# Attention scores as one float32r product over rows split into two 12-bit parts, with shifts by half entries and a lead of 8 slots

## The chip, the cores and the metric

The kernel runs on one core of a Trainium2 chip. The metric is the time of one execution on the device in microseconds (us). Below, PE is TensorE, DVE VectorE, ACT ScalarE, POOL GpSimd and SP SyncE, which here only issues transfers. Each engine works through its own list of instructions in order; semaphores join the lists.

## The reference

```python
def attention(target, source, mask, Wq, bq, Wk, bk, Wv, bv):   # (8,128,256), (8,128,256), (8,1,256)
    q = einsum('oc,bct->bot', Wq, target) + bq[None, :, None]  # k and v alike, from source
    dot = einsum('bhdt,bhds->bhts', q, k) / sqrt(8)            # 16 heads of 8 channels
    m = mask[:, :, :, None] * mask[:, :, None, :]
    dot = m * dot - (1.0 - m) * 1e6
    return einsum('bhts,bhds->bhdt', softmax(dot) * m, v)
x = x + tanh(g_xattn[0]) * attention(layernorm(x), ctx, mask, mask, ...)
x = x + tanh(g_ffn[0]) * ffn(layernorm(x))       # 256 -> 1024, silu, 1024 -> 256;
                                                 # inputs rounded to 8 bits a row, weights to -1, 0, 1
```

There are 8 entries (the b above), 128 channels and 256 positions; each of the 16 heads has a 256x256 matrix of scores for each entry.

## The kernel before

The attention is cut into 64 **slots**, slot s being heads 2(s mod 8) and 2(s mod 8)+1 of entry s div 8. A **pair** is two entries, 16 slots. In slot s PE does, in this order:

- the *exp scores* of slot s (`exp_scores`, L797), keys on the partitions, into one of two halves of `ps_exp`. ACT exponentiates them into `probs` (L459);
- side by side with them the *max scores* of slot s+AHEAD (`max_scores`, L788), queries on the partitions, into the three banks of `ps_max`. DVE takes the row maxima, negated, into `nmx` (L601, two per slot);
- `attend` (L815), `probs` times `v_aug` into `ps_pv`;
- what `events(s)` names: projections of a later pair, the feed-forward steps of an earlier entry (`y_turn`, `up`, `h_turn`, `down` and so on at slots 8b+10 to 8b+20), shifts.

All three kinds of bank are handed out in the order of the program (`take_exp`, `take_vec`), so a step of the feed-forward chain that waits for POOL, ACT or DVE holds up the scores behind it.

A score is one product of 32 rows. For each pair, `q4` and `k4` have for heads h with the same h mod 4 a group of 32 partitions: 8 rows of q or k, a mask row, a shift row, the rest zero. The shift row of q4 times the ones in k4 takes the row maximum off in the exp scores. The rows are put there by DMAs that SP issues: `fixed` (L206, L207, L209), `qk_to_rows` (L217, four for k, four for q of a pair, 64 KB each) and `shift_rows` (L222, one per entry, waited for by `exp_bank` at each entry's first slot). POOL first clears the pair's rows, and multiplies q and k by the mask (L326). Rows of the first pair are written without DMA, by eight projections with padded weights.

## Time and profile before

| | |
|---|---|
| three runs | 278.73 us median (278.72 to 279.9) |
| profiled execution, its span | 278.76 us |
| start, up to the first exp scores of slot 0 | 0 to 64.66 us |
| slots 0 to 63 | 64.66 to 245.97 us |
| feed-forward of the last entries and the stores | 245.97 to 278.76 us |

The whole time is the span of one program on one core. Windows below give for each stretch its length; then busy us (and instructions) of PE matmuls, PE weight loads, DVE, ACT and POOL; then the granted TensorE clock (1.00 is the upper level, 0.50 the lower), the busy share of the 16 DMA engines and what they moved in GB/s. In timelines the bracket is the idle time ahead of an instruction and what ended it. SPq is SP's queue: there the time is that of issuing the transfers, not of moving them.

### The profile page before, as it was taken

The page shows a single profiled execution, that of the slowest core. Times are in us where ns is not written, and L with a number is a line of the kernel's source. Part 1 is how long each engine was busy: PE and PEld are TensorE (multiplying, and loading weights), DVE is VectorE, ACT ScalarE, POOL GpSimd, SP SyncE. Part 2 cuts the span into 40 slices and gives each one's busy share as a digit, 9 for nine tenths or more (in the row PEclk, how much of TensorE's full clock was granted, in tenths as well). Part 3 has the DMA queues.
Part 4 walks back from the last instruction along what each step waited for, and adds up shares of the span by engine and source line. Part 5 has one row for each costly group of instructions (what it writes and reads, how often), then busy time and mean ns, then how long its engine had stood idle before and what let it go on. Part 6 is the DMA issues. An engine that isn't in the chain of part 4 may idle for free.

```text
span 278.8 us, 4807 instructions
## 1 busy us (share of the span) xinstructions
PE 207.9 (75%) x1900; PEld 116.0 (42%) x1908; DVE 138.3 (50%) x255; ACT 113.8 (41%) x136; POOL 99.7 (36%) x154
## 2 busy tenths in 40 slices
PE   0397789677878977785798879879869989945304
PEld 0144464344455543543354436445535535515102
DVE  3223553345457575776737577666766322232130
ACT  0133002551574546444454635536454566531011
POOL 4029992600004522556263232223413403512530
PEclk9998555555799999999989979988997999995555
DMA  4990000200000050010005000000000020000000
GB/s 132 320 344 1 0 15 24 54 16 0 2 2 5 21 59 2 0 18 1 2 19 61 1 2 0 5 0 2 6 0 2 23 76 0 21 0 0 19 0 19
DMA packets 7744, 8.89 MB, mean 32 GB/s; under 512 B 1544, under 2 KB 6296, under 8 KB 7720
## 3 DMA queue, kind: packets, MB, share of 16 engines
q1 hardware_dynamic: 4828, 5.91, 8.5%
q10 hardware_dynamic: 2896, 2.69, 2.8%
q8 instruction: 15, 0.25, 0.4%
q14 instruction: 5, 0.04, 0.1%
HBM read 5.65 MB, written 1.05 MB: 24 GB/s over the span
## 4 chain that ended last, share of the span: by engine, by line
PE 61%; DVE 17%; ACT 6%; POOL 6%; issue 5%; DMA 3%; ACTq 1%; POOLq 0%; DVEq 0%
PE ps_exp L797 23%; PE ps_max L788 10%; DVE nmx L601 8%; PE ps_pv L815 7%; DVE hb L646 3%; PE ps_max L826 3%; PE ps_max L873 3%; PE ps_exp L857 3%; DMA bias<-in_L_xattn_bq 3%; ACT probs L459 2%; PE ps_exp L865 2%; PE ps_max L702 2%; PE ps_exp L700 2%; PE ps_exp L720 2%; PE ps_exp L698 1%
## 5 line engine op out<-in xcount | busy, mean ns | idle before, releaser
L601 DVE TENSOR_REDUCE nmx<-ps_max 128x2 f32<-128x512 f32 x128 | 82.5, 687 | 70.8 <-PE ps_max L788 70.3
L459 ACT ACTIVATE probs<-ps_exp 128x1024 f32<-128x1024 f32 x64 | 65.6, 1025 | 74.3 <-PE ps_exp L797 74.3
L797 PE MATMUL ps_exp<-q,k 32*128 32x256 f32 x512 | 78.8, 427 | 21.3 <-DVE hb L646 10.6
L788 PE MATMUL ps_max<-k,q 32*128 32x256 f32 x512 | 89.1, 473 | 6.3 <-DVE nmx L601 6.3
L797 PEld LDWEIGHTS ps_exp<-q,k 32*128 32x128 f32 x512 | 48.5, 199 | 45.3 <-issue 24.9
L788 PEld LDWEIGHTS ps_max<-k,q 32*128 32x128 f32 x512 | 53.4, 222 | 16.5 <-DVE nmx L601 9.9
L815 PE MATMUL ps_pv<-probs,v_aug 128*32 128x256 f32 x512 | 43.0, 410 | 0.0
L259 POOL TENSOR_SCALAR rstd<-mv 128x1 f32<-128x1 f32 (+1 forms) x12 | 2.7, 229 | 71.1 <-DVE mv L520 37.1
L815 PEld LDWEIGHTS ps_pv<-probs,v_aug 128*32 128x32 f32 x512 | 10.4, 110 | 22.4 <-issue 21.8
L646 DVE SCALAR_TENSOR_TENSOR hb<-hb,ps_exp 128x1024 f32<-128x1024 f32 x8 | 9.7, 1215 | 18.7 <-ACT hb L497 18.7
L353 POOL TENSOR_SCALAR hs<-hs,ys 128x1 f32<-128x1 f32 x8 | 2.4, 300 | 45.9 <-DVE hs L649 45.9
L865 PE MATMUL ps_exp<-ident,hq 128*128 128x128 f16 x64 | 5.7, 241 | 12.7 <-POOL hq L358 12.1
L501 ACT ACTIVATE hT<-ps_exp 128x1024 bf16<-128x1024 f16 x8 | 8.2, 1024 | 13.9 <-PE ps_exp L865 13.7
L326 POOL TENSOR_TENSOR qk<-qk,mask_b 128x512 f32<-128x512 f32 x6 | 7.6, 1272 | 10.8 <-ACT qk L425 10.8
L865 PEld LDWEIGHTS ps_exp<-ident,hq 128*128 128x128 f16 x64 | 4.3, 107 | 16.8 <-issue 15.4
L497 ACT ACTIVATE hb<-ps_exp,ys 128x1024 f32<-128x1024 f32 x8 | 8.9, 1115 | 5.6 <-PE ps_exp L857 5.6
L425 ACT ACTIVATE qk<-ps_exp,bias 128x512 f32<-128x512 f32 x3 | 2.1, 688 | 22.0 <-PE ps_exp L700 22.0
L873 PE MATMUL ps_max<-w2T,hT 128*128 128x256 bf16 x64 | 10.1, 310 | 1.2 <-ACT hT L501 1.2
L622 DVE RECIPROCAL rec<-ps_max 128x32 f32<-128x32 f32 x8 | 2.9, 358 | 15.8 <-PE ps_max L826 15.8
L332 POOL TENSOR_SCALAR y<-x_sb,mv,rstd 128x256 f32<-128x256 f32 x8 | 9.9, 1243 | 0.9
L649 DVE TENSOR_REDUCE hs<-hb 128x1 f32<-128x1024 f32 x8 | 9.8, 1220 | 0.3
L655 DVE SCALAR_TENSOR_TENSOR x_sb<-ps_max,hs,x_sb 128x256 f32<-128x256 f32 x8 | 3.9, 484 | 12.1 <-PE ps_max L873 12.1
(119 smaller groups left out, 237.4 us busy)
## 6 DMA issues: line engine op xcount, KB each, us to landing
w_nat<-in_L_ffn_W ACTq DMA_DIRECT2D x2, 1024.0 KB, 10.4
out<-x_sb SPq DMA_DIRECT2D x8, 128.0 KB, 1.8
mask_b<-in_mask_Bx1x_fk SPq DMA_DIRECT2D x1, 768.0 KB, 7.4
k<-qk SPq DMA_DIRECT2D x12, 64.0 KB
q<-qk SPq DMA_DIRECT2D x12, 64.0 KB
c_sb<-in_ctx ACTq DMA_DIRECT2D x2, 256.0 KB, 6.3
x_sb<-in_x SPq DMA_DIRECT2D x2, 256.0 KB, 4.5
x_sb<-in_x SPq DMA_DIRECT2D x1, 512.0 KB, 8.4
```

The lines of the kernel that those rows point to most:

```text
L332: nc.gpsimd.tensor_scalar(y[:], x_sb[:, b, :], mv2[:, 0:1], rstd2[:], ALU.subtract, ALU.mult).then_inc(S["y_ready"], 1)
L459: nc.scalar.activation(probs[:, s % PROBS, :], ps_exp[:, exp_at[("exp", s)] % 2, :], ACT.Exp).then_inc(S["exp_done"], 1)
L497: nc.scalar.activation(hb[:], bank, ACT.Tanh, scale=ys[:, i, 3:4]).then_inc(S["tanh_done"], 1)
L601: nc.vector.tensor_reduce(nmx[:, b % 2, :, h % 4 * QH + h // 4], ps_max[:, at % VEC, :].rearrange("t (c s) -> t c s", c=2), AX_X, ALU.max, ...
L646: nc.vector.scalar_tensor_tensor(out=hb[:], in0=hb[:], scalar=1.0, in1=ps_exp[:, at % 2, :], op0=ALU.add, op1=ALU.mult).then_inc(S["up_out ...
L649: nc.vector.tensor_reduce(hs[:, b, 0:1], hb[:], AX_X, ALU.max, apply_absolute_value=True).then_inc(S["h_max"], 1)
L788: ins = nc.tensor.matmul(bank[:, c * T:(c + 1) * T], at_rows(q4, b, h)[:, c * 128:(c + 1) * 128], at_rows(k4, b, h), start=True, stop=True)
L797: ins = nc.tensor.matmul(bank[:, o:o + T], at_rows(k4, b, h)[:, c * 128:(c + 1) * 128], at_rows(q4, b, h), start=True, stop=True)
L815: ins = nc.tensor.matmul(ps_pv[32 * j:32 * j + 32, 0:T], v_aug[:, b // 2 % 2, v0:v0 + 32], probs[:, g % PROBS, o:o + T], start=(half == 0 ...
L826: ins = nc.tensor.matmul(bank[:, i * O_COLS:(i + 1) * O_COLS], pv_sb[:, f, c * 128:(c + 1) * 128], sel[:], start=True, stop=True)
L865: ins = nc.tensor.transpose(bank[:, 64 * c:64 * (c + 1)].bitcast(F16), hq[:, c * 128:(c + 1) * 128], ident16[:])
L873: ins = nc.tensor.matmul(bank[:, 0:T], hT[:, c * 128:(c + 1) * 128], w2T[:, c, :], start=(c == 0), stop=(c == FC - 1))
```

## The change

`q4` and `k4` become float32r. (A float32 product stands in the trace of before as two records: L797 has 512 of them for 256 instructions.) q and k are each split on POOL into a high and a low part of 12 bits (`split_qk`), and a row group holds 24 rows: high, high, low of q against high, low, high of k. The eight rows behind them (from `FIX_ROW`) hold three mask rows and the row maximum, split in two as well. So a unit now takes 12 copies of 64 KB for k and 12 for q (`unit_rows`, L243), and eight copies of fixed rows of 64 KB (`fix_rows`, L260), where it took four, four and three before.

The row maxima go out by half entries, four slots: `split_max` on POOL at slot 4i-4, a transpose on PE and a copy on ACT at slot 4i-3, then two DMAs on SP (L266). `exp_bank` waits for both at every fourth slot. AHEAD is 8 where it was 13, and the pairs' events move: k and q of pair p are projected at slots 16p-18 and 16p-17 where it was 16p-23 and 16p-22. The first pair is now two units of one entry each, whose rows also come by DMA at the start, in part from ACT's queue.

Besides, the mask is multiplied into x and ctx, biases are added by a product of three rows (`brow` with `qfix`), v is projected into `ps_exp` and copied by ACT where DVE and POOL handled it, the feed-forward weights are rounded on POOL instead of ACT, and LayerNorm's output is x*rstd+shift.

```diff
-    AHEAD = 13
+    AHEAD = 8
     QH = H // 4
-    MASK_ROW = HD
-    SHIFT_ROW = HD + 1
+    FIX_ROW = 3 * HD
+    SHIFT_HI = FIX_ROW + 3
+    SHIFT_LO = FIX_ROW + 4
+    FIX = 32 - FIX_ROW
...
+    UNITS = [(0, 1), (1, 1)] + [(2 * p, 2) for p in range(1, PAIRS)]
+    LATE = range(2, len(UNITS))
...
-        q4 = sb("q4", [128, PAIRS, QH, 2 * T], F32)
-        k4 = sb("k4", [128, PAIRS, QH, 2 * T], F32)
+        q4 = sb("q4", [128, PAIRS, QH, 2 * T], F32R)
+        k4 = sb("k4", [128, PAIRS, QH, 2 * T], F32R)
         qk = sb("qk", [128, 2, 2 * T], F32)
-        mrow = sb("mrow", [4, B * T], F32)
-        one_t = sb("one_t", [4, 2 * T], F32)
-        mflat = sb("mflat", [16, 128], F32)
+        parts = sb("parts", [128, 2, 2, 2 * T], F32R)
...
-        PAIR_EVENTS = {"clear": -16, "stats": -14, "xn": -12, "k": -10, "q": -9, "rows": -8}
-        V_AT = 8
-        ENTRY_EVENTS = {"shift": 9 - AHEAD, "att": 10, "back": 11,
-                        "y": 12, "y_max": 13, "y_quant": 13, "y_turn": 14, "up": 15, "h": 16, "h_quant": 16, "h_turn": 18,
-                        "down": 20}
-        W_EVENTS = {"w_total": -5, "w_round": -3, "w_clip": 0, "w_turn1": 2, "w_turn2": 3}
+        ld_x = [sem(f"x_in{n}") for n in range(3)]
+        ld_c = [sem(f"ctx_in{n}") for n in range(3)]
+        ld_m = [sem(f"mask_in{n}") for n in range(3)]
+        qk_rows = [sem(f"qk_rows_in{n}") for n in range(len(UNITS))]
+        k_rows0 = [sem(f"k_rows_first{n}") for n in range(2)]
+        q_rows0 = [sem(f"q_rows_first{n}") for n in range(2)]
+        fix_in0 = [sem(f"fix_rows_first{n}") for n in range(2)]
+        fix_in = sem("fix_rows_in")
+
+        UNIT_EVENTS = {"stats": -14, "xm": -13, "cm": -12, "k": -10, "q": -9}
+        V_AT = 5
+        ENTRY_EVENTS = {"att": 10, "back": 11, "y": 12, "y_max": 13, "y_quant": 13, "y_turn": 14, "up": 15, "h": 16,
+                        "h_quant": 16, "h_turn": 18, "down": 20}
+        W_EVENTS = {"w_sum": -5, "w_total": -3, "w_scale": -2, "w_round": -1, "w_clip": 1, "w_turn1": 3, "w_turn2": 5}
         LAST = HP * (B - 1) + 21
 
         def events(s):
             use = [(w, 0) for w, at in W_EVENTS.items() if s == at]
-            use += [(w, p) for p in range(1, PAIRS) for w, at in PAIR_EVENTS.items() if s == 16 * p - AHEAD + at]
+            use += [(w, n) for n in LATE for w, at in UNIT_EVENTS.items() if s == HP * UNITS[n][0] - AHEAD + at]
             use += [("v", p) for p in range(PAIRS) if s == 16 * p - V_AT]
+            use += [("split", i) for i in range(2 * B) if s == 4 * i + 4 - AHEAD]
+            use += [("shift", i) for i in range(2 * B) if s == 4 * i + 5 - AHEAD]
             return use + [(w, b) for b in range(B) for w, at in ENTRY_EVENTS.items() if s == HP * b + at]
...
+        PARTS = {"q": (0, 0, 1), "k": (0, 1, 0)}
+
+        def part_rows(what, n, j, i):
+            p, cols = unit_cols(n)
+            rows = k4 if what == "k" else q4
+            return (rows[32 * j + HD * i:32 * j + HD * (i + 1), p, :, cols].bitcast(F32),
+                    parts[32 * j:32 * j + 32, "qk".index(what), PARTS[what][i], cols].bitcast(F32))
+
+        def first_fix(what, j):
+            rows, of = (k4, kfix) if what == "k" else (q4, qfix)
+            return (rows[32 * j + FIX_ROW:32 * j + 32, 0, :, :].bitcast(F32),
+                    of[:, 0, :].bitcast(F32).unsqueeze(1).to_broadcast([FIX, QH, 2 * T]))
+
+        def rest_fix(what, j, p):
+            rows, of = (k4, kfix) if what == "k" else (q4, qfix)
+            return (rows[32 * j + FIX_ROW:32 * j + 32, p, :, :].bitcast(F32),
+                    of[:, p % 2, :].bitcast(F32).unsqueeze(1).to_broadcast([FIX, QH, 2 * T]))
...
-            def fixed(p):
-
-                sp.wait_ge(S["rows_clear"], p)
-                sp.wait_ge(S["mrow_ready"], 1)
-                every = [4, QH, 2 * T]
-                of = mask[2 * p:2 * p + 2].rearrange("b o t -> o (b t)").unsqueeze(1)
-                sp.dma_start(q4[MASK_ROW::32, p, :, :], of.to_broadcast(every)).then_inc(fixed_rows[p], 16)
-                sp.dma_start(k4[MASK_ROW::32, p, :, :],
-                             mrow[:, p * 2 * T:(p + 1) * 2 * T].unsqueeze(1).to_broadcast(every)).then_inc(fixed_rows[p], 16)
-                sp.dma_start(k4[SHIFT_ROW::32, p, :, :], one_t[:].unsqueeze(1).to_broadcast(every)).then_inc(fixed_rows[p], 16)
-
-            def qk_to_rows(p):
-
-                sp.wait_ge(S["rows_clear"], p)
-                for o, rows in ((1, k4), (0, q4)):
-                    sp.wait_ge(S["qk_ready"], 2 * p - o)
-                    for j in range(4):
-                        sp.dma_start(rows[32 * j:32 * j + HD, p, :, :], qk[32 * j:32 * j + 32, o, :]).then_inc(qk_rows[p], 16)
-
-            def shift_rows(b):
-                sp.wait_ge(S["mix_out"], mix_at[("shift", b)] + 1)
-                dst = q4[SHIFT_ROW::32, b // 2, :, (b % 2) * T:(b % 2 + 1) * T]
-                sp.dma_start(dst, negm[:]).then_inc(S["shift_in"], 16)
...
+            def unit_rows(what, n):
+                for j in range(4):
+                    for i in range(3):
+                        sp.dma_start(*part_rows(what, n, j, i)).then_inc(qk_rows[n], 16)
+
+            sp.wait_ge(S["first_hi"], 4)
+            sp.wait_ge(S["first_lo"], 4)
+            unit_rows("k", 1)
+            unit_rows("q", 1)
+            load_x(2, B, ld_x[2])
+            load_mask(2, B, ld_m[2])
+
+            def late_rows(what, n):
+                sp.wait_ge(S["split_qk"], 2 * (n - 2) + (2 if what == "q" else 1))
+                unit_rows(what, n)
+
+            def fix_rows(p):
+                sp.wait_ge(S["fix_rest"], 2 * p)
+                for j in range(4):
+                    for what in "kq":
+                        sp.dma_start(*rest_fix(what, j, p)).then_inc(fix_in, 16)
+
+            def shift_rows(i):
+                b, e = i // 2, i % 2
+                sp.wait_ge(S["mix_out"], mix_at[("shift", i)] + 1)
+                for half, row in ((0, SHIFT_HI), (1, SHIFT_LO)):
+                    sp.dma_start(q4[row::32, b // 2, 2 * e:2 * e + 2, (b % 2) * T:(b % 2 + 1) * T].bitcast(F32),
+                                 negm[HP * half:HP * (half + 1), :].bitcast(F32)).then_inc(S["shift_in"], 16)
 
             for s in range(-AHEAD, SLOTS):
                 for what, n in events(s):
-                    if what == "clear":
-                        fixed(n)
-                    if what == "rows":
-                        qk_to_rows(n)
+                    if what in ("k", "q"):
+                        late_rows(what, n)
+                        if what == "k":
+                            fix_rows(UNITS[n][0] // 2)
                     if what == "shift":
                         shift_rows(n)
...
+            def fixed(of, col, p, at, done):
+
+                t, to = fix_t[:, col, :], of[:, p % 2, :]
+                m = mask_b[0:FIX, 2 * p:2 * p + 2, :].rearrange("p b t -> p (b t)") if p else m8[:]
+                link(nc.gpsimd.tensor_scalar(t, m, fix_by[:, col:col + 1], fix_by[:, 2:3] if col else 0.0,
+                                             ALU.mult, ALU.add))
+                link(nc.gpsimd.tensor_copy(to, t))
+                link(nc.gpsimd.tensor_scalar(to, to.bitcast(F32), ident[0:FIX, at:at + 1], 0.0, ALU.mult, ALU.add))
+                nc.gpsimd.tensor_tensor(to, to.bitcast(F32), t, ALU.subtract).then_inc(done, 1)
+
+            def late_fixed(p):
+                if p == 2:
+                    for half in range(2):
+                        pool.wait_ge(fix_in0[half], 16 * 4)
+                    pool.wait_ge(S["first_ready"], len(FIRST))
+                if p == 3:
+                    pool.wait_ge(fix_in, 16 * 8)
+                if p >= 2:
+                    pool.wait_ge(S["mix_out"], mix_at[("v", p - 2)] + 1)
+                fixed(qfix, 0, p, 2, S["fix_rest"])
+                fixed(kfix, 1, p, 1, S["fix_rest"])
...
+            def split_qk(what, n):
                 o = "qk".index(what)
-                pool.wait_ge(S["mix_out"], mix_at[(what, p)] + 1)
-                nc.gpsimd.tensor_tensor(qk[:, o, :], qk[:, o, :], mask_b[:, 2 * p:2 * p + 2, :].rearrange("p b t -> p (b t)"),
-                                        ALU.mult).then_inc(S["qk_ready"], 1)
+                pool.wait_ge(S["mix_out"], mix_at[(what, n)] + 1)
+                if n == 2:
+                    pool.wait_ge(qk_rows[1], 16 * 24)
+                    for half in range(2):
+                        pool.wait_ge(k_rows0[half], 16 * 6)
+                        pool.wait_ge(q_rows0[half], 16 * 6)
+                else:
+                    pool.wait_ge(qk_rows[n - 1], 16 * 24)
+                link(nc.gpsimd.tensor_copy(parts[:, o, 0, :], qk[:, o, :]))
+                nc.gpsimd.tensor_tensor(parts[:, o, 1, :], qk[:, o, :], parts[:, o, 0, :].bitcast(F32),
+                                        ALU.subtract).then_inc(S["split_qk"], 1)
+
+            def split_max(i):
+                b, e = i // 2, i % 2
+                pool.wait_ge(S["vec_out"], vec_at[("max", 2 * (HP * b + 4 * e + 3) + 1)] + 1)
+                if i >= 2:
+                    pool.wait_ge(S["exp_full"], exp_at[("shift", i - 2)] + 1)
+                of = nmx[:, b % 2, :, HP * e:HP * (e + 1)]
+                link(nc.gpsimd.tensor_copy(nsp[:, e, :, 0, :].bitcast(F32R), of))
+                nc.gpsimd.tensor_tensor(nsp[:, e, :, 1, :], of, nsp[:, e, :, 0, :], ALU.subtract).then_inc(S["split_max"], 1)
...
+                    if what == "cm":
+                        mask_ctx(UNITS[i][0], 2, S["cm_ready"])
+                        late_fixed(UNITS[i][0] // 2)
                     if what in ("k", "q"):
-                        mask_qk(what, i)
-                    if what == "v":
-                        mask_v(i)
+                        split_qk(what, i)
+                    if what == "split":
+                        split_max(i)
...
             def exp_bank(g):
-                if g % HP == 0:
-                    pe.wait_ge(S["shift_in"], 16 * (g // HP + 1))
+                if g % 4 == 0:
+                    pe.wait_ge(S["shift_in"], 32 * (g // 4 + 1))
                 return take_exp(("exp", g))
 
             def max_scores(bank, g, hh, c):
```

On SP's queue, around the third pair's rows, this stood before (L206 to L209 are `fixed`, L217 `qk_to_rows`, L222 `shift_rows`):

```order
L206 DMA q<-in_mask_Bx1x_fk 4x4x512
L207 DMA k<-mrow 4x4x512
L209 DMA k<-one_t 4x4x512
L222 DMA q<-negm 4x4x256
L217 DMA k<-qk 8x4x512 x4
L217 DMA q<-qk 8x4x512 x4
L222 DMA q<-negm 4x4x256
```

and this stands there now, once for each of the three later pairs (L266 is `shift_rows`, two DMAs for each shift: first the shift of slots 0, 16 or 32, at the end that of slots 4, 20 or 36):

```order
L266 DMA q<-negm 4x2x256 [waits mix_out]
L266 DMA q<-negm 4x2x256
L243 DMA k<-parts 8x4x512 [waits split_qk]
L243 DMA k<-parts 8x4x512 x11
L260 DMA k<-kfix 8x4x512 [waits fix_rest]
L260 DMA q<-qfix 8x4x512
L243 DMA q<-parts 8x4x512 [waits split_qk]
L243 DMA q<-parts 8x4x512 x11
L266 DMA q<-negm 4x2x256 [waits mix_out]
L266 DMA q<-negm 4x2x256
```

(of the eight fixed copies, L260, the first two are shown). Eight copies with three fixed ones well ahead of them became 32 in one piece, and the shift of slots 4, 20 or 36 stands directly behind them.

At the program's start SP issued all loads before anything else:

```order
L191 DMA wqkv<-in_L_xattn_Wv 128x128
L192 DMA x_sb<-in_x 128x2x256
L193 DMA mrow<-in_mask_Bx1x_fk 4x2048
L187 DMA mask_b<-in_mask_Bx1x_fk 128x1536
L195 DMA x_sb<-in_x 128x4x256
L197 DMA c_sb<-in_ctx 128x2x256 x2
L206 DMA q<-in_mask_Bx1x_fk 4x4x512
```

and now the load of entries 2 to 7 of x stands behind the row copies of the first two units:

```order
L227 DMA k<-kfix 8x4x512
L227 DMA q<-qfix 8x4x512
L222 DMA k<-parts 8x4x256 x6
L243 DMA k<-parts 8x4x256 x12
L243 DMA q<-parts 8x4x256 x12
L207 DMA x_sb<-in_x 128x6x256
L210 DMA mask_b<-in_mask_Bx1x_fk 128x1536
L266 DMA q<-negm 4x2x256 x2
```

(eight fixed copies, L227, and twelve of L222 in all; the repeats are cut here). That load, and with it what POOL makes of x, moved behind 36 row copies and eight fixed ones.

On POOL this stands now between the loaded x and the second pair's first split (L380 and L383 make `xm`, L310 masks ctx, L335 to L339 are `fixed`, L395 `split_qk`, L405 `split_max`):

```order
L380 TENSOR_SCALAR xm<-x_sb,rstd,shift_x 128x256 x2
L383 TENSOR_TENSOR xm<-xm,mask_b 128x512
L310 TENSOR_TENSOR c_sb<-c_sb,mask_b 128x512
L335 TENSOR_SCALAR fix_t<-mask_b,fix_by 8x512
L337 CAST qfix<-fix_t 8x512
L338 TENSOR_SCALAR qfix<-qfix,ident 8x512
L339 TENSOR_TENSOR qfix<-qfix,fix_t 8x512
L405 CAST nsp<-nmx 128x2x8
L406 TENSOR_TENSOR nsp<-nmx,nsp 128x2x8
L395 CAST parts<-qk 128x512
L396 TENSOR_TENSOR parts<-qk,parts 128x512
```

(L335 to L339 come a second time, for `kfix`). Before, two passes of L319 over x and one of L326 stood there.

## Rows read from the trace of the kernel before

**Rows 1.** Windows by stage; the columns are those of the table above.

```profile
0.00:64.66 64.66, 44.55 (x142) 23.69 (x143) 24.89 (x60) 15.05 (x17) 31.65 (x41) 0.70 0.31 98
64.66:245.97 181.31, 152.25 (x1695) 85.48 (x1703) 105.12 (x183) 93.83 (x113) 59.30 (x96) 0.94 0.07 13
```

**Rows 2.** Timeline of slot 14: start, us, engine, line, operation, idle before.

```profile
103.65 0.48 PE L797 MATMUL ps_exp<-q,k 32*128 32x256 f32 x2 [0.35 <-DVE nmx L601]
103.94 0.41 PE L797 MATMUL ps_exp<-q,k 32*128 32x256 f32 x2
104.16 0.41 PE L797 MATMUL ps_exp<-q,k 32*128 32x256 f32 x2
104.73 0.64 PE L815 MATMUL ps_pv<-probs,v_aug 128*32 128x256 f32 x8
104.86 1.29 DVE L601 TENSOR_REDUCE nmx<-ps_max 128x2 f32<-128x512 f32 x2 [0.44 <-PE ps_max L788]
```

**Rows 3.** Timeline of slots 14 to 17: the feed-forward chain's operations.

```profile
105.52 0.48 POOL L345 TENSOR_SCALAR yq<-y,ys 128x256 f16<-128x256 f32 x1
106.14 0.27 PE L848 MATMUL ps_exp<-ident,yq 128*128 128x128 f16 x2 [0.77 <-POOL yq L345]
106.34 0.48 PE L797 MATMUL ps_exp<-q,k 32*128 32x256 f32 x2
109.06 1.11 ACT L497 ACTIVATE hb<-ps_exp,ys 128x1024 f32<-128x1024 f32 x1 [0.52 <-PE ps_exp L857]
112.65 0.48 PE L797 MATMUL ps_exp<-q,k 32*128 32x256 f32 x2 [1.98 <-DVE hb L646]
```

**Rows 4.** Lines with their shapes kept apart: count, busy and mean ns, idle.

```profile
L797 PEld LDWEIGHTS ps_exp<-q,k 32*128 32x128 f32 x512 | 48.5, 199 | 45.3 <-issue 24.9 <-DVE hb L646 12.9 <-ACT probs L459 4.1
L326 POOL TENSOR_TENSOR qk<-qk,mask_b 128x512 f32<-128x512 f32 x6 | 7.6, 1272 | 10.8 <-ACT qk L425 10.8
L319 POOL TENSOR_SCALAR xn<-x_sb,mv,rstd 128x256 f32<-128x256 f32 x6 | 7.4, 1233 | 0.2
L425 ACT ACTIVATE qk<-ps_exp,bias 128x512 f32<-128x512 f32 x3 | 2.1, 688 | 22.0 <-PE ps_exp L700 22.0
L283 POOL TENSOR_SCALAR mrow<-mrow 4x2048 f32<-4x2048 f32 x1 | 1.9, 1890 | 0.1
```

**Rows 5.** Timeline of SP's queue: issue time and us of the third pair's rows.

```profile
94.88 2.88 SPq L217 DMA_DIRECT2D k<-qk  x4
97.80 2.81 SPq L217 DMA_DIRECT2D q<-qk  x4
101.82 0.56 SPq L222 DMA_DIRECT2D q<-negm  x1
```

**Rows 6.** Windows of 1 us over those copies; last two columns DMA share, GB/s.

```profile
96.00:97.00 1.00, 1.00 (x19) 0.84 (x18) 0.66 (x2) 0.15 (x1) 0.77 (x1) 1.00 0.26 96
100.00:101.00 1.00, 1.00 (x21) 0.26 (x14) 0.62 (x2) 0.49 (x1) 0.62 (x2) 1.00 0.50 64
104.00:105.00 1.00, 1.00 (x24) 0.55 (x16) 0.56 (x3) 0.25 (x2) 0.40 (x2) 1.00 0.16 13
```

**Rows 7.** Page, part 6: DMA issues, count, KB each, us to landing.

```profile
x_sb<-in_x SPq DMA_DIRECT2D x2, 256.0 KB, 4.5
out<-x_sb SPq DMA_DIRECT2D x8, 128.0 KB, 1.8
```

**Rows 8.** Timeline of PE: the first exp scores of slots 4, 20, 31, 36.

```profile
77.84 0.48 PE L797 MATMUL ps_exp<-q,k 32*128 32x256 f32 x2
120.80 0.48 PE L797 MATMUL ps_exp<-q,k 32*128 32x256 f32 x2 [0.65 <-DVE nmx L601]
156.14 0.48 PE L797 MATMUL ps_exp<-q,k 32*128 32x256 f32 x2
171.50 0.48 PE L797 MATMUL ps_exp<-q,k 32*128 32x256 f32 x2 [0.65 <-DVE nmx L601]
```

**Rows 9.** Timeline of PE in slot 1, at the lower clock.

```profile
72.67 1.08 PE L815 MATMUL ps_pv<-probs,v_aug 128*32 128x256 f32 x8
```

More of the change, by code:

```diff
@@ L8 @@
 F16 = mybir.dt.float16
+F32R = mybir.dt.float32r
 ALU = mybir.AluOpType
@@ new lines, in _, with first_k_rows, first_fix_rows @@
+            sp.dma_start(wqkv[:, 0, :], Wq).then_inc(S["ld_wq"], 16)
+            load_mask(0, 1, ld_m[0])
+            load_x(1, 2, ld_x[1])
+            load_mask(1, 2, ld_m[1])
+            sp.dma_start(mflat[:], mask.rearrange("b o (c s) -> (b o c) s", s=128)).then_inc(S["ld_mflat"], 16)
+            def first_k_rows(i, half):
+                for j in (2 * half, 2 * half + 1):
+                    sp.dma_start(*part_rows("k", 0, j, i)).then_inc(k_rows0[half], 16)
+            def first_fix_rows(half):
+                for j in (2 * half, 2 * half + 1):
+                    for what in "kq":
+                        sp.dma_start(*first_fix(what, j)).then_inc(fix_in0[half], 16)
@@ new lines, in _ @@
+            sp.wait_ge(S["fix0"], 2)
+            first_fix_rows(0)
+            sp.wait_ge(S["first_hi"], 1)
+            first_k_rows(0, 0)
+            first_k_rows(2, 0)
+            sp.wait_ge(S["first_lo"], 1)
+            first_k_rows(1, 0)
+            first_fix_rows(1)
+            for i in range(3):
+                first_k_rows(i, 1)
+            def unit_rows(what, n):
+                for j in range(4):
+                    for i in range(3):
+                        sp.dma_start(*part_rows(what, n, j, i)).then_inc(qk_rows[n], 16)
@@ new lines, in _ @@
+            sp.wait_ge(S["first_hi"], 4)
[10 more added lines that the diff above has]
+                for j in range(4):
+                    for what in "kq":
+                        sp.dma_start(*rest_fix(what, j, p)).then_inc(fix_in, 16)
@@ new lines, in first_hi, with first_q_rows @@
+            def first_hi(n):
+                what, b = FIRST[n]
+                act.wait_ge(S["first_ready"], n + 1)
+                nc.scalar.activation(parts[:, "qk".index(what), 0, b * T:(b + 1) * T], first_bank[what, b],
+                                     ACT.Copy).then_inc(S["first_hi"], 1)
+            def first_q_rows(i, half):
+                for j in (2 * half, 2 * half + 1):
+                    act.dma_start(*part_rows("q", 0, j, i)).then_inc(q_rows0[half], 16)
+            copy_turned("k")
@@ L398, in _ @@
+            for i in range(3):
+                first_q_rows(i, 1)
+            first_hi(2)
+            first_hi(3)
+            act.dma_start(w_nat[0].rearrange("p (c d) -> p c d", c=FC),
+                          W1.rearrange("(c p) d -> p c d", p=128)).then_inc(S["ld_w1"], 16)
+            act.dma_start(w_nat[1].rearrange("p (a f) -> p a f", a=DC),
+                          W2.rearrange("(a p) f -> p a f", p=128)).then_inc(S["ld_w2"], 16)
+            load_ctx(2, B, ld_c[2])
             for o, g in ((0, g_xattn), (1, g_ffn)):
@@ L595, in row_max @@
+            unit_stats(0)
+            first_q_fix()
+            bias_rows()
+            first_normalise(0)
+            unit_stats(1)
+            first_lo(0)
+            first_normalise(1)
+            for i in range(1, 4):
+                first_lo(i)
             def row_max(g, hh):
```

517 lines of the change are left out of this document (250 added, 267 removed).

## The prediction

> **What bounds the kernel now.** I first cut the span into its stages by windows. The 64 slots take 181.3 us of the 278.76, 2.83 us each; PE is busy for 152 of them, DVE for 105, ACT for 94, POOL for 59, and the transfers have a share of 0.07 [rows 1]. The profiled span is the median run's time (278.73) within 0.03 us, so I make the sum against 278.8. A measurement of this kernel can tell about 0.5% (1.4 us) from no change.
>
> Then the timeline of one slot. In slot 14 the scores start at 103.65, when DVE has given a bank back; four steps of 0.22 us follow, DVE starts its two row maxima at 104.86 and attend fills the rest of PE [rows 2]. The first maximum ends half of 1.29 us later, at 105.5, and the next scores could start soon after: a ring of about 2.05 us. They start at 106.34 instead, since `y_turn` ahead of them waits for POOL's `yq` until 106.14, and slot 17 waits for `hb` (ACT, then DVE) until 112.65 [rows 3]. So about four slots in eight are paced by the ring of scores and maxima, and the other four by the feed-forward chain, on which faster scores do nothing. Averages hide this: PE is 84% busy, but much of that is covered.
>
> Last, SP's queue, since the change multiplies what stands there. Eight copies take 2.88 and 2.81 us to issue, 0.71 us each, the small shift behind them 0.56 us [rows 5]. The transfers move 96 GB/s in their first us (from about 96.1, 1.2 us after the first issue), 64 GB/s in the middle, and end at about 104.2 [rows 6]. That is 8.1 us for 8 copies of 64 KB: 1.02 us each, slower than the issue.
>
> **Part 1, the scores.** Four steps a slot before. Now the max scores of slot s+8 use the same two row groups as the exp scores of slot s (8 slots are 16 heads, a multiple of 4; 13 slots are 26), so two products at a time run side by side where four did. With one pass for two, it is four steps again: at best 0.11 us each (half of 0.22), at worst 0.20, the time of one weight load [rows 2, 4]. I take 0.15: 0.07 x 4 = 0.28 us less per slot where the ring paces, in 4 slots of 8: 1.1 us per entry. For the 32 such slots that is 9 us, with bounds of 3 and 14.
>
> At this place the Trainium skill speaks against the change: "TensorE: Matmul & The Clock Gate", Part 3, says that a weight load overlaps products in flight only where its row group differs. By that a step here would be a load and a product one after the other; no row of before can show it, since there four groups alternate. It is the fourth rival below.
>
> **Part 2, the start.** POOL now makes the fixed rows before the first copy: the first mask and x land at about 6 us (4.5 us for such a load [rows 7], issued at about 1.5), then the ctx mask (0.64, half of L326), the statistics (about 1) and four passes for `kfix` (0.47 by L283, twice about 0.8 between L283 and L326, 1.27 by L326: 3.3) [rows 4]. So copies start at about 11. SP issues 36 row copies and 8 fixed ones, 36 x 0.71 + 8 x 0.56 = 30 us [rows 5], and only then, at 41, the load of x for entries 2 to 7. That lands 4.5 us or more later [rows 7]: 46. Behind it stand statistics (3), `xm` (2 x 1.23 + 1.27), the ctx mask (1.27), two sets of fixed rows (2 x 3.3), a split of maxima (1): 15.6 us of POOL, 62 [rows 4]. PE's shift, maxima and k projection take 3, ACT's copy 0.69, POOL's split 1.27 + 0.96 (the cast as twice 0.48 [rows 3]): the second pair's k rows can be issued at about 67, 62 to 72. The first exp scores come at about 65, as before (64.66 [rows 1]). So nothing is lost up to there; the price is that the copies come late.
>
> **Part 3, the queue.** This is the large term. Behind the k and q rows of each later pair SP has the shift of the next four slots, which `exp_bank` waits for. From the split of k, the time L until that shift has landed is bounded from both sides. Issue alone: 24 x 0.71 + 8 x 0.56 + 2 x 0.56 = 22.6, and 1.8 for the landing [rows 5, 7]: 24. Landing at the measured rate: 1.2 + 32 x 1.02 + 2 = 36 [rows 6]. The copies now go to four bands of eight rows in each group instead of one, so part may run at the early rate of 96 GB/s (0.68 us each, 22 us for 32): I take L = 31, between the two.
>
> In "SBUF — State Buffer", section "Door 1: The DMA port swizzle", the Trainium skill says that eight neighbouring partitions reach two of the 16 ports. The 64 GB/s of one band [rows 6] agrees with it in kind; by two ports for every copy L would stay at the landing bound.
>
> - Slot 4: 67 + 31 = 98, against 77.84 before [rows 8].
> - Slot 4 to the k event behind slot 14: before 106.34 - 77.84 = 28.5 [rows 3, 8]. Now plus 3 (POOL holds the third pair's fixed rows, 6.6 us, partly in the way of `yq`, and twice as many shifts; less 1.3 for part 1 and the q projection that moved behind): 31.5. Then 0.69 + 2.2 + 31 until slot 20: 98 + 65.4 = 163.4, against 120.80. Five slots and 14.5 us were there to cover it.
> - Slots 20 to 31: 156.14 - 120.80 = 35.3 [rows 8], now 35; again 33.9: slot 36 at 232.3, against 171.50.
> - From slot 36 to the end: 278.76 - 171.50 = 107.3 [rows 8], less 2 to 3 for part 1 (the later half of it is paced by the same chain): 105.
>
> Sum: 232.3 + 105 = **337 us**. Three stalls of about 20 us carry it; behind each the scores, attend, ACT and DVE wait, since PE is in order. What moved from ACT to POOL (rounding the weights) and from POOL and DVE to ACT (v) lies inside the first stall and I cost it at nothing; if that stall were gone, the rounding, twice 2048 columns at 1.9 us (L283), would add up to 3.8 [rows 4].
>
> With L = 24 the same sum is 337 - 21 = 316; with L = 36, 352; the start's 5 us move it by 5.
>
> **Rivals.**
> 1. The copies are cheap: if SP's copies go out and land within the 11.6 us that five slots leave (14.5 less 2.9), 0.35 us each, no stall is left. Then 278.8 - 9 and 1 or 2 lost at the weights: 271; with steps of 0.11, 266. It ends on the other side: three stalls must add up to less than 9, which is L below 14.6 or 0.43 us per copy. Against it: 0.71 us of issue in both groups of copies [rows 5]. Chance 0.11.
> 2. The stall is partly given back: while PE waits, POOL, ACT and DVE finish the chain, and the eight slots behind each stall run at the ring, 2.0 instead of 2.83: 3 x 8 x 0.8 = 19 less, 318; with L = 24, 297. For it: the chain is what holds four slots of eight [rows 3]. Against it: most of the chain's steps are ordered behind slots, so that they stall too. Chance 0.17.
> 3. Float32r isn't one pass: two passes with two groups side by side are 0.43 us a step, 0.86 more per slot in the two thirds of slots where PE paces: 337 + 36 = 373. Nothing of before shows this type. Chance 0.06.
> 4. PE is slower than I say: either loads don't overlap (0.20 + 0.11 a step, 0.16 x 4 more than I took, in 32 slots: 20 us; the page above would have it so), or the clock falls to its lower level in each stall and stays there for a few slots, where attend takes 1.08 for 0.64 [rows 2, 9] and scores twice as long: about 1 us a slot in 18 slots. Each gives about 356. Chance 0.16.
>
> My forecast, the three stalls as summed, has 0.50.
>
> **The numbers.** The likeliest case gives 337, its own range by L and the start is 314 to 354. The range of 296 to 364 takes in rivals 2 and 4 and leaves out 1 and 3 (0.17). Faster: rival 1, 0.11. Same: L near 14.6, 0.02. Slower: 0.87.
>
> **What would show it.** In the trace of the changed kernel: exp scores at slots 4, 20 and 36 with an idle time of 12 to 25 us ended by the transfer into `q`; SP's queue issuing copies without a break in these stretches at 0.6 to 0.8 us each; score steps between 0.11 and 0.20; x's second load issued at about 41. The prediction is wrong if the shift's two DMAs land within 12 us of the split, if the stalls stand elsewhere (POOL's fixed rows before a shift, the first slots), or if score steps are 0.3 or more.

## The result and the profile after

The changed kernel takes 382.98 us (median of 4 runs, 381.56 to 386.13) against 279.31 for the kernel before on the same chip: a ratio of 1.373, 95% interval 1.364 to 1.381. The profiled execution has 384.2 us. The prediction was 337 us with a range of 296 to 364: the sign and the three stalls were right, the time was 47 us short by the profiled execution. Here and below, medians are over all runs of a kernel, while ratios and their intervals leave out the runs in a slower state, more than 1.5% above the fastest run of the same kernel.

Windows of the changed kernel by stage, with the columns of [rows 1]: the start, slots 4 to 14, 20 to 30 and 36 to 47.

```profile
0.00:72.84 72.84, 24.19 (x72) 13.15 (x73) 20.09 (x45) 9.10 (x17) 26.45 (x53) 1.00 0.41 104
103.53:150.72 47.19, 37.37 (x225) 20.57 (x225) 17.53 (x33) 16.58 (x22) 15.61 (x29) 0.50 0.01 2
186.40:232.93 46.53, 35.20 (x238) 18.82 (x240) 20.88 (x38) 17.08 (x23) 19.72 (x38) 0.65 0.01 2
264.55:305.12 40.57, 36.08 (x254) 20.14 (x257) 21.35 (x36) 17.60 (x23) 8.67 (x24) 0.67 0.01 2
```

The slots of before ran at a granted clock of 0.94 [rows 1]; these run at 0.50 to 0.67, although PE is busy for 76 to 89% of them. (The 1.00 of the start is no sign of a fast PE: just behind it, where the clock is still recorded as 1.00, attend takes 1.08 us, at 82.72 below, as it does at the lower level [rows 9].) None of the three later windows holds a stall behind SP's queue.

SP's queue of the changed kernel around the second pair's rows, the counterpart of [rows 5], with x's second load ahead of it (rows in between left out; the last row runs four shifts together, of which the first two DMAs are the ones that slot 4 waits for):

```profile
47.47 0.44 SPq L207 DMA_DIRECT2D x_sb<-in_x  x1
...
73.57 8.57 SPq L243 DMA_DIRECT2D k<-parts  x12
82.19 0.71 SPq L260 DMA_DIRECT2D k<-kfix  x1
...
86.77 1.28 SPq L260 DMA_DIRECT2D q<-qfix  x1
...
90.75 10.15 SPq L243 DMA_DIRECT2D q<-parts  x12
100.94 45.73 SPq L266 DMA_DIRECT2D q<-negm  x8
```

and PE ahead of that stall, then at slot 4, the first that waits for a shift behind those copies, and in a later slot in which the clock was up:

```profile
82.72 1.08 PE L918 MATMUL ps_pv<-probs,v_aug 128*32 128x256 f32 x8
...
103.53 0.58 PE L898 MATMUL ps_exp<-q,k 32*128 32x256 f32 x2 [15.95 <-DMA q<-negm]
103.91 0.42 PE L889 MATMUL ps_max<-k,q 32*128 32x256 f32 x2
104.13 0.41 PE L898 MATMUL ps_exp<-q,k 32*128 32x256 f32 x2
104.68 1.08 PE L918 MATMUL ps_pv<-probs,v_aug 128*32 128x256 f32 x8
...
305.71 0.28 PE L898 MATMUL ps_exp<-q,k 32*128 32x256 f32 x2
305.83 0.28 PE L889 MATMUL ps_max<-k,q 32*128 32x256 f32 x2
306.04 0.64 PE L918 MATMUL ps_pv<-probs,v_aug 128*32 128x256 f32 x8
```

The first fifteen or so copies are issued at about 0.7 us each, the later ones at 0.85 (row copies) to about 1.28 (fixed rows); no row shows what slows SP there. From the first copy to the exp scores of slot 4 it is 30.0 us. The idle times ended by the shift's transfer are 15.95 us here, 14.79 at slot 20 and 13.12 at slot 36. The same rows show the price of the lower clock: exp and max scores alternate on the same two row groups, steps are 0.22 us, and attend takes 1.08; at the upper level the steps are 0.12 and attend 0.64 (attend at both levels as in [rows 2, 9]). Attend takes 1.08 us in all 11 slots of the second window, and 1.04 to 1.08 in 7 slots each of the third and fourth.

A second wait, on POOL, that the prediction had inside its 3 us: the scores of slot 14 stand behind `turn_shift`, the transpose of the split maxima (L943), and that behind POOL.

```profile
135.74 1.27 POOL L310 TENSOR_TENSOR c_sb<-c_sb,mask_b 128x512 f32<-128x512 f32 x1
136.99 0.68 POOL L335 TENSOR_SCALAR fix_t<-mask_b,fix_by 8x512 f32<-8x512 f32 x1
...
142.72 1.25 POOL L339 TENSOR_TENSOR kfix<-kfix,fix_t 8x512 fp32r<-8x512 f32 x1
143.93 0.19 POOL L405 CAST nsp<-nmx 128x16 fp32r<-128x16 f32 x1
...
144.56 0.58 PE L943 MATMUL ps_exp<-ident,nsp 128*16 128x128 f32 x2 [7.86 <-POOL nsp L406]
```

POOL goes through the ctx mask and two sets of fixed rows, 8.2 us in one piece, before it comes to the split of 0.4 us that PE waits for. The same stands at slot 30.

### The profile page after: what moved, and what is told of

Its sections match the earlier page's. It is cut to its first block, busy times and chain, and to the rows that moved or that the text cites. A ratio compares the mean times of both kernels' runs of the same rounds, so it can differ in the third digit from the quotient of the medians.

```text
span 384.2 us, 4136 instructions
## 1 busy us (share of the span) xinstructions
PE 229.7 (60%) x1422; PEld 125.6 (33%) x1430; DVE 138.1 (36%) x247; ACT 113.0 (29%) x148; POOL 117.1 (30%) x239
## 4 chain that ended last, share of the span: by engine, by line
PE 36%; SPq 29%; POOL 14%; DVE 7%; DMA 5%; issue 5%; ACT 2%; POOLq 0%; DVEq 0%; ACTq 0%
SPq L243 18%; PE ps_pv L918 8%; PE ps_exp L898 7%; SPq L260 6%; PE ps_max L889 4%; SPq L222 3%; PE ps_max L976 3%; PE ps_max L928 3%; DVE nmx L691 3%; DMA q<-negm 3%; PE ps_exp L960 2%; PE ps_exp L806 2%; DVE hb L741 2%; SPq L227 2%; PE ps_exp L787 2%
## 5 line engine op out<-in xcount | busy, mean ns | idle before, releaser
L898 PE MATMUL ps_exp<-q,k 32*128 32x256 f32 x256 | 55.3, 442 | 59.1 <-DMA q<-negm 43.9
L889 PE MATMUL ps_max<-k,q 32*128 32x256 f32 x256 | 47.9, 385 | 29.6 <-DMA k<-parts 20.1
L898 PEld LDWEIGHTS ps_exp<-q,k 32*128 32x128 f32 x256 | 34.3, 267 | 84.5 <-DMA q<-negm 44.8
L918 PE MATMUL ps_pv<-probs,v_aug 128*32 128x256 f32 x512 | 61.4, 569 | 0.0
L889 PEld LDWEIGHTS ps_max<-k,q 32*128 32x128 f32 x256 | 36.7, 286 | 31.5 <-issue 21.1
L943 PE MATMUL ps_exp<-ident,nsp 128*16 128x128 f32 x32 | 8.5, 362 | 29.7 <-POOL nsp L406 29.7
L605 ACT ACTIVATE negm<-ps_exp 16x256 fp32r<-16x256 f32 x16 | 5.9, 369 | 39.8 <-PE ps_exp L943 39.1
L405 POOL CAST nsp<-nmx 128x16 fp32r<-128x16 f32 x16 | 3.6, 223 | 44.3 <-DVE nmx L691 44.3
L928 PE MATMUL ps_max<-sel,pv_sb 128*128 128x72 f32 x64 | 15.4, 422 | 0.0
L968 PE MATMUL ps_exp<-ident,hq 128*128 128x128 f16 x64 | 8.2, 308 | 11.6 <-POOL hq L439 11.5
L741 DVE SCALAR_TENSOR_TENSOR hb<-hb,ps_exp 128x1024 f32<-128x1024 f32 x8 | 9.7, 1215 | 14.7 <-ACT hb L615 14.7
L928 PEld LDWEIGHTS ps_max<-sel,pv_sb 128*128 128x128 f32 x64 | 14.6, 333 | 0.8 <-DVE nmx L691 0.8
L976 PE MATMUL ps_max<-w2T,hT 128*128 128x256 bf16 x64 | 14.1, 397 | 1.2 <-ACT hT L619 1.2
L943 PEld LDWEIGHTS ps_exp<-ident,nsp 128*16 128x16 f32 x32 | 1.8, 93 | 38.6 <-issue 32.9
## 6 DMA issues: line engine op xcount, KB each, us to landing
c_sb<-in_ctx ACTq DMA_DIRECT2D x1, 768.0 KB, 14.7
```

The source lines that it names most:

```text
L741: nc.vector.scalar_tensor_tensor(out=hb[:], in0=hb[:], scalar=1.0, in1=ps_exp[:, at % 2, :], op0=ALU.add, op1=ALU.mult).then_inc(S["up_out ...
L889: ins = nc.tensor.matmul(bank[:, c * T:(c + 1) * T], at_rows(q4, b, h)[:, c * 128:(c + 1) * 128], at_rows(k4, b, h), start=True, stop=True)
L898: ins = nc.tensor.matmul(bank[:, o:o + T], at_rows(k4, b, h)[:, c * 128:(c + 1) * 128], at_rows(q4, b, h), start=True, stop=True)
L918: ins = nc.tensor.matmul(ps_pv[32 * j:32 * j + 32, 0:T], v_aug[:, b // 2 % 2, v0:v0 + 32], probs[:, g % PROBS, o:o + T], start=(half == 0 ...
L928: ins = nc.tensor.matmul(bank[:, i * O_COLS:(i + 1) * O_COLS], pv_sb[:, f, c * 128:(c + 1) * 128], sel[:], start=True, stop=True)
L968: ins = nc.tensor.transpose(bank[:, 64 * c:64 * (c + 1)].bitcast(F16), hq[:, c * 128:(c + 1) * 128], ident16[:])
```

## The experiments

The first four runs take the suspected costs one by one: the queue, the float32r product by itself (in the changed kernel undone, in the kernel before put in), and POOL's order.

**Shifts issued by ACT.**

```diff
-                    if what == "shift":
-                        shift_rows(n)
...
+                        act.wait_ge(S["mix_out"], mix_at[("shift", i)] + 1)
+                        for half, row in ((0, SHIFT_HI), (1, SHIFT_LO)):
+                            act.dma_start(q4[row::32, b // 2, ...], negm[...]).then_inc(S["shift_in"], 16)
```

> The two DMAs of each shift are issued by ACT, behind its own copy of the maxima, instead of by SP behind the row copies; nothing else is changed. Queue theory (the shift waits for its turn on SP): the idle times ahead of slots 4, 20 and 36 (15.95, 14.79 and 13.12 us, 43.9 in all) shrink to under 3 us each; a few us come back at slot 8, whose maxima of slot 16 wait for the second pair's rows. 383 - 36 = 347 us (340 to 355). Rival, transfer theory (the 16 DMA engines are taken by the copies whoever issues): the shift still lands with the copies, the idle times stay over 10 us and the time within 8 us of 383.

Measured 353.93 us, ratio 1.281 (1.252 to 1.309). PE at slots 4 and 8:

```profile
88.33 0.39 PE L894 MATMUL ps_exp<-q,k 32*128 32x256 f32 x2 [1.02 <-DMA q<-negm]
...
104.18 0.58 PE L894 MATMUL ps_exp<-q,k 32*128 32x256 f32 x2 [4.67 <-DMA q<-parts]
```

The idle times at slots 4 and 20 shrink to 1.02 and 0.76 us, and none ended by the shift is left at slot 36, though SP issues its fixed rows at the same time (from 81.84 on; ACT the shift at 81.78): the shift waited for its turn on SP, not for the transfer engines. The queue theory holds. Some 8 us of idle time come back as waits for the rows themselves: 4.67 us at slot 8, 1.57 and 2.20 at slots 24 and 40. By the ratios the edit is worth 26 us; the idle time at the three slots had been 44.

**Scores as float32 in the changed kernel.**

```diff
-                ins = nc.tensor.matmul(bank[...], at_rows(q4, b, h)[...], at_rows(k4, b, h), start=True, stop=True)
+                ins = nc.tensor.matmul(bank[...], at_rows(q4, b, h)[...].bitcast(F32), at_rows(k4, b, h).bitcast(F32), start=True, stop=True)
```

> The changed kernel with its scores multiplied as float32 from the same rows (both operands read as float32), so that each score is two records again; rows, copies, events unchanged. Clock theory (one-pass scores leave PE with so little work that the granted clock stays at its lower level): the clock in slots 36 to 47 rises from 0.67 to above 0.85, score steps stay at about 0.21 us, attend takes 0.64 instead of 1.08, and the time falls by 10 to 25 us in spite of twice the passes: 358 to 373. Rival, work theory (the clock fell because of the long stalls and stays there whatever the scores are): clock unchanged, score steps 0.43, 0.86 us more in some 35 slots: 405 to 415.

Measured 491.02 us (473.19 to 499.29; the runs spread too far for a ratio; the profiled execution has 497.1). Both theories missed their times, the rival too, though it was right that the clock would not rise. A window of 100 us within the slots:

```profile
330.00:430.00 100.00, 96.39 (x500) 56.94 (x502) 32.46 (x55) 27.24 (x34) 14.17 (x38) 0.55 0.01 1
```

and the scores and attend of one slot:

```profile
200.25 1.22 PE L898 MATMUL ps_exp<-q,k 32*128 32x256 f32 x4
201.27 1.06 PE L889 MATMUL ps_max<-k,q 32*128 32x256 f32 x4
202.12 1.06 PE L898 MATMUL ps_exp<-q,k 32*128 32x256 f32 x4
...
203.97 1.08 PE L918 MATMUL ps_pv<-probs,v_aug 128*32 128x256 f32 x8
```

PE is busy for 96% of this stretch, where the slots of before have 84% [rows 1], and the clock is 0.55. So neither an idle PE nor the single pass can be all that lowers the clock. A step takes 0.85 us, four times the 0.22 of the one-pass form at the same clock and not twice, as I had it from the two records; that is why the time lies so far above the rival's. One difference from the kernel before that these scores keep is the pairing: a lead of 8 slots puts exp and max scores on the same two row groups, two products side by side, where a lead of 13 had four. The runs with a lead of 9 and of 12 slots below test it.

**Scores as float32r in the kernel before.** Rows rounded once, not split (scores less exact), the mask row of q from ones, POOL's clearing by a product with 0.

```diff
-        q4 = sb("q4", [128, PAIRS, QH, 2 * T], F32)
-        k4 = sb("k4", [128, PAIRS, QH, 2 * T], F32)
+        q4 = sb("q4", [128, PAIRS, QH, 2 * T], F32R)
+        k4 = sb("k4", [128, PAIRS, QH, 2 * T], F32R)
```

> The kernel before with float32r scores alone: its ten rows hold q, k and the maxima rounded to that type once, not split, so scores are less exact; the mask row of q is copied from ones, and POOL clears rows by a product with 0 instead of a fill. Lead 13, four groups side by side, eight copies a pair as before. Clock theory: there are no stalls here, and yet the granted clock of the slots falls from 0.94 to 0.75 or less, and the time does not fall: 280 to 300. Rival, as the prediction had it (one pass saves 3 to 14 us where the ring paces, clock as before): 265 to 276.

Measured 275.3 us, ratio 0.990 (0.969 to 1.010): no difference that these runs can tell. The same kernel once more, with more runs:

> The kernel before with float32r scores again (rows rounded once, not split), in more rounds: whether one pass is worth anything there. From its first runs (275.3 us beside 280.9): 2% faster, 0.975 to 0.99. If its lower clock gives back all that the single pass saves: 0.995 to 1.005.

Measured 274.2 us, ratio 0.982 (0.977 to 0.987): faster by 1.8%. A window over its slots:

```profile
62.00:240.00 178.00, 140.40 (x1258) 71.82 (x1254) 104.45 (x184) 94.62 (x115) 66.63 (x97) 0.75 0.07 13
```

So both theories are half right. One pass saves PE time (140 busy us in the slots for 152 in [rows 1]), and the clock goes from 0.94 to 0.75, with no idle time of PE over 3.3 us in these slots; what is left is 4.6 us by the medians, about half of the 9 us that part 1 had, with the clock of before, for the single pass. What the other changes of this edit, POOL's clearing and the mask row, do to the time was not measured by itself.

**POOL's fixed rows four slots earlier.**

```diff
-        UNIT_EVENTS = {"stats": -14, "xm": -13, "cm": -12, "k": -10, "q": -9}
+        UNIT_EVENTS = {"stats": -14, "xm": -13, "cm": -16, "k": -10, "q": -9}
```

> The changed kernel with POOL's ctx mask and fixed rows of a later pair four slots earlier (event cm at -16 instead of -12), where POOL is idle. POOL theory (slots 14 and 30 wait 8 us for the split of the maxima that stands behind y and 8 us of fixed rows on POOL): slots 14 and 30 take 3 us instead of 10, 383 - 15 = 368 (364 to 373). Rival (POOL is late for another reason, or the wait moves on to the next step): within 5 us of 383.

Measured 371.41 us, ratio 1.323 (1.283 to 1.364), 14 us less by the ratios. Slot 14 comes 2.69 us behind slot 13 where it was 10.6, slot 30 2.12 where it was 10.2; the stalls at slots 20 and 36 grow by 4.4 and 2.1 us, since PE arrives there earlier, and the one at slot 4 by 2.0. The POOL theory holds.

**Lead 9.** The next four runs test the pairing. With 9 slots, 18 heads, exp and max scores of a step fall on different row groups.

```diff
-    AHEAD = 8
+    AHEAD = 9
```

> The changed kernel with a lead of 9 slots instead of 8, nothing else: exp scores and max scores of one step then use different row groups, so four products stand side by side instead of two. Row-group theory: each slot has two steps instead of four, 0.43 us less at the lower clock in some 40 slots paced by PE, the clock itself rises little with one-pass scores: 383 - 17 = 366 us (358 to 373). Rival (the pairing doesn't matter, the three stalls and POOL pace all): above 377.

Measured 351.32 us, ratio 1.257 (1.249 to 1.265): 32 us less by the ratios, twice the expectation. It does not come from the cover that one slot more of lead gives: the idle times ended by the shift are 14.79, 18.16 and 15.49 us, no shorter in sum than before the edit. The clock rises too: slots 36 to 47 take 32.9 us for 40.6.

```profile
241.01:273.95 32.94, 27.31 (x256) 13.70 (x257) 21.05 (x36) 17.60 (x23) 8.60 (x24) 0.82 0.01 3
```

**Lead 9 and float32 scores.** Both edits above.

> Lead of 9 slots and scores multiplied as float32 from the same rows: beside the run with lead 8 and float32 scores (491 us, clock 0.57 and 0.55 in its slots although PE was busy for 89 to 96%) only the pairing differs. Row-group theory (what keeps the upper clock is rows at work side by side, not busy time): four groups side by side bring the clock of the slots back above 0.85, score steps to 0.21, and the time to 350 to 375. Rival (the clock was lost in the stalls and stays low): clock below 0.65, score steps 0.43, 390 to 420.

Measured 362.27 us, ratio 1.299 (1.292 to 1.305), against 491 with lead 8 (473.19 in the fastest run). Slots 36 to 47, and PE behind the stall at slot 36 and in a later slot:

```profile
249.69:285.66 35.97, 31.45 (x352) 17.70 (x353) 21.46 (x36) 17.59 (x23) 8.64 (x24) 0.95 0.01 3
```

```profile
249.69 0.80 PE L898 MATMUL ps_exp<-q,k 32*128 32x256 f32 x2 [12.14 <-DMA q<-negm]
...
251.71 1.08 PE L918 MATMUL ps_pv<-probs,v_aug 128*32 128x256 f32 x8
...
255.32 0.64 PE L918 MATMUL ps_pv<-probs,v_aug 128*32 128x256 f32 x8
...
265.62 0.48 PE L898 MATMUL ps_exp<-q,k 32*128 32x256 f32 x2
265.63 0.48 PE L889 MATMUL ps_max<-k,q 32*128 32x256 f32 x2
265.94 0.38 PE L898 MATMUL ps_exp<-q,k 32*128 32x256 f32 x2
266.70 0.64 PE L918 MATMUL ps_pv<-probs,v_aug 128*32 128x256 f32 x8
```

Exp and max scores start together again, 0.01 us apart, and the clock of these slots is 0.95, directly behind a stall of 12 us. The stall does take the clock down: attend is at 1.08 in slot 36. But in slot 37 it is back at 0.64 and it stays there through slot 47, as it came back one or two slots behind the other two stalls. In the changed kernel it came back only 16, 4 and 1 slots behind the stalls, and fell again in between. So the stalls alone do not keep the clock down, and the row-group theory holds against its rival: the lead is worth at least 110 us with float32 scores, by the fastest runs of the two.

**Three edits together**, with one-pass and with float32 scores (the bitcasts above).

```diff
-    AHEAD = 8
+    AHEAD = 9
...
-        UNIT_EVENTS = {"stats": -14, "xm": -13, "cm": -12, "k": -10, "q": -9}
+        UNIT_EVENTS = {"stats": -14, "xm": -13, "cm": -16, "k": -10, "q": -9}
...
-                        shift_rows(n)
+                            act.dma_start(q4[row::32, b // 2, ...], negm[...]).then_inc(S["shift_in"], 16)
```

> Three edits together on the changed kernel: shifts issued by ACT, fixed rows made four slots earlier, lead 9; scores one-pass as in the change. If the three costs are separate, their savings add: 383 - 29 - 12 - 17 = 325 us (315 to 335). If they hide each other: above 340.

> The same three edits, and scores multiplied as float32. Row-group theory: without stalls and with four groups side by side the clock of the slots is as before the change, above 0.88, and float32 is no slower than one pass at the lower clock: 295 to 320 us, below the one-pass form of it. Rival (one pass is worth more than the clock, as in the kernel before with float32r scores): 10 us or more above the one-pass form.

Measured 330.65 us, ratio 1.187 (1.178 to 1.196), within its range, and 325.0 us, ratio 1.162 (1.156 to 1.169). One by one the edits gave 26, 14 and 32 us by their ratios, 72 in all; together 52: most of the rest comes back as idle time of 7.4 us at slot 7 and 7.1 at slot 23, where PE's program waits for the next pair's rows (the profile names no releaser there; at slot 39 of the run with x early, below, it names the transfer of q's rows). The float32 form is ahead by 6 us, with a clock of 0.91 for the one-pass form's 0.74 over the whole execution, and its slots 36 to 47 read

```profile
207.41:249.27 41.86, 32.09 (x353) 17.77 (x353) 22.24 (x39) 17.51 (x23) 10.41 (x29) 0.92 0.17 39
```

of which 5.24 us are the same wait at slot 39; without it they would take 36.6 us, near the 34.2 between 171.50 [rows 8] and the first scores of slot 48 before the change (205.65). This form missed its range (295 to 320); it has those waits and a start that ends at 80 us.

**Lead 12 in the kernel before.** The pairing alone, with none of the change.

```diff
-    AHEAD = 13
+    AHEAD = 12
```

> The kernel before with one number changed: a lead of 12 slots instead of 13, so that exp scores and max scores of a step use the same row groups and stand two side by side. Scores float32, eight copies a pair, no splits. Row-group theory: steps double in number, the granted clock of the slots falls from 0.94 to below 0.65, and the slots take about 5 us each as in the run with lead 8 and float32: 278 + 64 x 2 = 400 us or more (390 to 460). Rival (a lead of one slot less is only one slot less of cover, and the low clock needs stalls or one-pass scores): 278 to 300.

Measured 370.63 us, ratio 1.307 (1.296 to 1.317).

```profile
60.00:150.00 90.00, 84.30 (x588) 55.66 (x590) 38.67 (x67) 31.23 (x36) 18.64 (x24) 0.75 0.04 8
150.00:250.00 100.00, 93.89 (x631) 57.57 (x630) 43.73 (x73) 34.66 (x42) 24.43 (x41) 0.74 0.03 7
```

Scores at the two levels of the clock, 3 us apart:

```profile
203.71 0.60 PE L788 MATMUL ps_max<-k,q 32*128 32x256 f32 x4
204.14 0.60 PE L797 MATMUL ps_exp<-q,k 32*128 32x256 f32 x4
...
207.15 1.06 PE L788 MATMUL ps_max<-k,q 32*128 32x256 f32 x4
208.00 1.06 PE L797 MATMUL ps_exp<-q,k 32*128 32x256 f32 x4
```

One slot of lead costs 85 us by the ratio. PE is busy for 94% of these windows, so a wait for lost cover is not the cost. The direction is as forecast, the size smaller (390 to 460, and a clock below 0.65, were expected), since the clock swings between its levels (0.75 on the mean, steps of 0.43 and 0.85 us) instead of staying low.

**The start and the copies.** Beside the three edits with float32 scores: x's second load ahead of the first row copies; then k and q three slots earlier as well.

```diff
+            load_x(2, B, ld_x[2])
+            load_mask(2, B, ld_m[2])
             def first_k_rows(i, half):
...
-        UNIT_EVENTS = {"stats": -14, "xm": -13, "cm": -16, "k": -10, "q": -9}
+        UNIT_EVENTS = {"stats": -16, "xm": -15, "cm": -16, "k": -13, "q": -12}
```

> The run with the three edits and float32 scores, and besides the loads of x and the mask for entries 2 to 7 issued by SP ahead of the first units' row copies instead of behind them. Start theory (x arriving at about 53 sets the first exp scores at 80 by way of POOL's fixed rows and xm): the first exp scores come at about 65, the second pair's rows are out 12 us earlier, the wait at slot 7 shrinks: 325 - 16 = 309 us (303 to 315). Rival (the first units' row copies and maxima set the start): above 319.

> As the run before, and k and q of each later pair projected three slots earlier, so that their 32 copies have 13 slots until the maxima that need them. Landing theory (about 31 us from the split to the last row, as at slot 4 of the changed kernel): the waits at slots 23 and 39 (5.0 and 5.2 us idle) go: 10 us less than that run. Rival (the wait moves on to another step of POOL or ACT): under 4 us less.

Measured 316.9 us, ratio 1.132 (1.124 to 1.140), and 319.85 us, ratio 1.143 (1.135 to 1.151). With x early the first exp scores come at 69.89 instead of 80.19; 8 us of the 16 expected arrive at the end, outside the expected range; the wait at slot 23 grows from 5.0 to 9.5 us. With k and q earlier that wait is gone (slot 23 follows slot 22 by 2.70 us), and another takes its place, at slot 9 and, with 9.95 us, at slot 25:

```profile
99.16 1.26 POOL L302 TENSOR_TENSOR c_sb<-c_sb,mask_b 128x512 f32<-128x512 f32 x1
...
106.15 1.25 POOL L331 TENSOR_TENSOR kfix<-kfix,fix_t 8x512 fp32r<-8x512 f32 x1
107.36 0.19 POOL L397 CAST nsp<-nmx 128x16 fp32r<-128x16 f32 x1
107.99 0.59 PE L940 MATMUL ps_exp<-ident,nsp 128*16 128x128 f32 x2 [10.45 <-POOL nsp L398]
```

My event table had put the fixed rows ahead of another split: the POOL wait of slot 14 over again, 10.45 us long. The rival of that run is right.

## Why the prediction was right and wrong

Against the sum, stretch by stretch of the profiled execution:

| stretch | forecast, us | measured, us | difference |
|---|---|---|---|
| to slot 4 | 98 | 103.5 | +5.5 |
| slot 4 to 15 | 31.5 | 47.2 | +15.7 |
| slot 15 to 20 | 33.9 | 35.7 | +1.8 |
| slot 20 to 31 | 35 | 46.5 | +11.5 |
| slot 31 to 36 | 33.9 | 31.6 | -2.3 |
| slot 36 to the end | 105 | 119.7 | +14.7 |

- **The queue (part 3), right, in part by luck.** L, the time from the split of k until the shift has landed, was taken as 31 and is 30.0 at slot 4 and 33.7 and 29.6 at slots 20 and 36 (from the first copy to the exp scores). The run with the shifts on ACT settles that it is the turn on SP. The value was chosen between two bounds, by the rate at which copies might land; but the issue alone takes 27.4 of the 30.0 us (73.57 to 100.94), because SP's pace fell from 0.7 us a copy to 0.85 to 1.28, which the sum of the issue (0.71 and 0.56) did not have. The stalls are 13 to 16 us for the 20 forecast, as PE comes to these slots later.
- **The start (part 2), right in kind, 6.6 us short.** x's second load was issued at 47.47 (41 forecast), since all copies, fixed ones too, took about 0.7 us or more; the k rows went out at 73.57 (67). That nothing is lost up to the first exp scores was wrong: they come at 72.84 (65 forecast), but the stall at slot 4 covers that loss.
- **Part 1, the step that failed.** "It is four steps again: at best 0.11 us each (half of 0.22), at worst 0.20" named the pairing, counted the steps rightly, and kept the clock of before for them; "0.28 us less per slot" rests on that. At the upper level the step is 0.12. But the slots ran at 0.50 to 0.67, and at the lower level a step is 0.22, what it was before the change, so that the saving is gone, while attend takes 1.08 for 0.64 (in 25 of the 34 slots of the three windows). The runs on the kernel before show that each half of the change to the scores lowers the clock by itself, from 0.94 to 0.75 with one pass and to 0.75 with the pairing. Rival 4 had the lower clock, but only for 18 slots behind the stalls, and by the stalls. In the changed kernel attend takes 1.08 ahead of the first stall already (82.72), and the run with lead 9 and float32 scores has stalls of 12 to 15 us and is back at the upper level one or two slots behind each; the kernel before with a lead of 12 loses the clock in slots where PE is never idle for over 2.5 us. Undoing the pairing alone is worth 32 us.
- **POOL, mis-sized.** "Now plus 3 (POOL holds the third pair's fixed rows, 6.6 us, partly in the way of `yq`": the fixed rows stood in the way of the split of maxima instead, 7.86 us at slot 14 and 8.38 at slot 30; for slots 20 to 31 the sum had nothing for them (35 for 35.3). By the run that moves them they cost 14 us.
- The Trainium skill's rule on weight loads ("TensorE: Matmul & The Clock Gate", Part 3), by which a step would be 0.31 us at the upper clock by the prediction's estimate, does not hold here: products on the same two row groups follow each other by 0.12 us (at 305.71 and 305.83 above), less than the 0.20 of one load [rows 4].

The pairing's 32 us and POOL's 14 come to about the 47 that were missing, though no run undid both and nothing else, part 1's saving of 9 us and POOL's 3 were in the sum already, and the start's 5.5 us are in the table besides; so these shares overlap somewhere, and the split is not settled to better than several us. How much of the pairing's share is the doubled number of steps, and how much the clock, stays open: lead 9 changes both. Why the clock follows the pairing is not shown either; the runs show only that it does.

No version tried with split rows beats the kernel before; the best has 316.9 us. Only float32r on rows that are rounded once, without the split, is faster, by 1.8%.
